# A six-stage decoder: new order in the gated attention's rounds, two convolution parts by ScalarE and GpSimd, and first-batch preparation moved to VectorE in two later stages

**Profiler page.** One profiled execution on the slowest core, in us unless ns is written; L12 is line 12 of the kernel. 1 busy time (PEld: TensorE's weight loads), 2 busy tenths in 40 slices (PEclk: granted clock), 3 DMA queues, 4 the chain that ended last, 5 costly groups with the idle time before them and its releaser, 6 DMA issues. The chain is left out here.

```text
span 3039.0 us, 40736 instructions
## 1 busy us (share of the span) xinstructions
PE 2583.7 (85%) x14766; PEld 1465.2 (48%) x14766; DVE 1788.6 (59%) x3633; ACT 1322.3 (44%) x2615; POOL 571.1 (19%) x336
## 2 busy tenths in 40 slices
PE   4789889888689489995589985999999999999687
PEld 3455555555457378884233333334434434333246
DVE  4567766676444501113476753877777777878375
ACT  1343443344133022221055761467676676677530
POOL 2210111011000322221543208033024014000000
PEclk8899999999799589997689997899999999999889
DMA  1000000000110556553132205424223322420000
GB/s 44 14 19 10 19 19 16 13 20 10 52 33 12 211 161 195 181 180 88 55 84 64 83 12 131 97 75 92 58 59 70 96 59 49 96 43 1 30 0 28
DMA packets 133155, 195.91 MB, mean 64 GB/s; under 512 B 18044, under 2 KB 111880, under 8 KB 127112
## 3 DMA queue, kind: packets, MB, share of 16 engines
q1 hardware_dynamic: 124840, 183.60, 21.4%
q0 software_dynamic: 8160, 10.26, 2.0%
HBM read 138.30 MB, written 55.53 MB: 64 GB/s over the span
## 5 line engine op out<-in xcount | busy, mean ns | idle before, releaser
L1844 DVE TENSOR_REDUCE xa_at_part<-xa_bank 128x1 f32<-128x400 f32 (+5 forms) x1280 | 638.4, 551 | 208.8 <-PE xa_bank L1773 116.2
L1936 ACT ACTIVATE xa_at_pr<-xa_bank 128x512 f32<-128x512 f32 (+4 forms) x1088 | 535.1, 562 | 218.2 <-PE xa_bank L1793 146.6
L1773 PE MATMUL xa_bank<-xa_con_k,xa_con_q 96*128 96x400 bf16 (+1 forms) x1024 | 289.5, 344 | 6.6 <-DMA xa_con_k<-con_k_parts 3.8
L1793 PE MATMUL xa_bank<-xa_con_q,xa_con_k 99*128 99x512 bf16 (+1 forms) x832 | 259.7, 384 | 15.0 <-ACT xa_at_pr L1936 14.1
L1810 PE MATMUL xa_bank<-xa_at_pr,xa_con_V 128*17 128x512 f32 (+1 forms) x1664 | 223.4, 607 | 0.1
L1773 PEld LDWEIGHTS xa_bank<-xa_con_k,xa_con_q 96*128 96x128 bf16 x1024 | 95.9, 98 | 257.0 <-issue 151.1
L1504 ACT ACTIVATE ex_hT<-ex_bank,ex_b 128x256 f32<-128x256 f32 x184 | 87.1, 473 | 294.1 <-PE ex_bank L1354 294.1
L1844 DVE TENSOR_REDUCE sa_at_part<-sa_bank 128x1 f32<-128x512 f32 x256 | 160.4, 683 | 52.8 <-PE sa_bank L1773 52.8
L1354 PE MATMUL ex_bank<-ex_xsT,ex_W 128*128 128x256 f32 x736 | 164.2, 382 | 0.9 <-DVE ex_xsT L1448 0.9
L357 POOL TENSOR_TENSOR ga_cv<-ga_cv,ga_raw 128x511 f32<-128x511 f32 (+2 forms) x48 | 55.1, 1148 | 575.7 <-ACT ga_raw L747 573.0
L1366 PE MATMUL ex_bank<-ex_W,ex_hT 128*128 128x256 f32 x736 | 162.7, 379 | 0.0
(11 more groups left out here) (423 smaller groups left out, 4715.2 us busy)
## 6 DMA issues: line engine op xcount, KB each, us to landing
ex_W<-in_ex_w SPq DMA_DIRECT2D x46, 1024.0 KB, 7.1
con_k_parts<-xa_parts SPq DMA_DIRECT2D x24, 400.2 KB
xa_con_k<-con_k_parts SPq DMA_DIRECT2D x16, 600.4 KB, 8.1
ga_w<-in_ga_w SPq DMA_DIRECT2D x16, 448.0 KB
xa_con_k<-con_k_parts SPq DMA_DIRECT2D x16, 400.2 KB, 9.7
sa_q_parts<-sa_parts SPq DMA_DIRECT2D x48, 128.0 KB
sa_sa_q<-sa_q_parts SPq DMA_DIRECT2D x16, 384.0 KB, 3.8
own_q_parts<-xa_parts SPq DMA_DIRECT2D x48, 128.0 KB
```

The source lines that it names most:

```text
L1773: mm = pe.matmul(dst[:, 0:N], c.kind.q[c.u][0:Heads.ROWS, h, t * P:(t + 1) * P], c.kind.k[c.u][0:Heads.ROWS, h, at:at + N], start=True, st ...
L1793: mm = pe.matmul(dst[0:kn, 0:hi - lo], c.kind.k[c.u][0:Heads.FULL, 2 * pp + a, at:at + kn], c.kind.q[c.u][0:Heads.FULL, 2 * pp + a, lo:hi] ...
L1844: top = dve.reduce_max(self.part[i % 2][:, t, h, chunk:chunk + 1], self.side_bank(self.plan.index[unit])[:, 0:N], axis=AX)
L1936: act.activation(self.pr[0:kn, pair % self.PROBS, a, 0:hi - lo], self.bank[0:kn, one % self.SCORES, 0:hi - lo], ACT.Exp, scale=self.SCALE) ...
```

**Timings so far.**

| what | value |
|---|---|
| median of three runs | 3038.45 us (3037.21 to 3042.21) |
| the profiled execution's own time | 3040.87 us |
| its span | 3039.0 us |
| busy: TensorE, VectorE, ScalarE, GpSimd | 85%, 59%, 44%, 19% |
| from one round of the gated attention to the next (GpSimd's first convolution add, 614.54 to 658.74 us) | 44.2 us |
| start of self-attention's work on GpSimd, its first scores | 1437.74 us, 1510.21 us |
| start of cross-attention's work on GpSimd, its first scores | 1822.24 us, 1884.13 us |

**Reference program.**

```python
qkv = jnp.concatenate([x @ Wq, x @ Wk, x @ Wv], axis=-1)
pad = jnp.pad(qkv, ((0, 0), (KW - 1, 0), (0, 0)))
conv = sum((pad[:, i:i + Tx, :] * Wconv[:, i] for i in range(KW)))
qkv = jax.nn.silu(conv)
q, k, v = jnp.split(qkv, [HQ * HK, HQ * HK + HKV * HK], axis=-1)
...
k = k / (jnp.linalg.norm(k, axis=-1, keepdims=True) + EPS)
...
d = jnp.exp(gt)[..., None, None]
Hkk = d * Hkk + kt[..., :, None] * kt[..., None, :]
Hkv = d * Hkv + kt[..., :, None] * vt[..., None, :]
xq = qt
for _ in range(N_CHEB):
    xq = qt - CHEB_DAMP * jnp.einsum('bhk,bhkl->bhl', xq, Hkk)
ot = jnp.einsum('bhk,bhkv->bhv', xq, Hkv)
...
o = o * alpha[..., None]
o = o * jax.lax.rsqrt(jnp.mean(o * o, axis=-1, keepdims=True) + EPS) * norm_w
return o.reshape(Bx, Tx, HQ * HV) @ Wo
```

**Modification.** In the gated attention, query part 0 is convolved as part 1 was: ScalarE writes four scaled copies, GpSimd adds three of them to the first. TensorE projects parts 2, 3 and 1, then transposes the normalized output of the round before, and projects part 0 after that. ScalarE names its SiLU table ahead of the copies. The products and the exponential for the decay Ed come after the first half of the decays Dm. The second product Xs of a pass is taken after the first two Wm of the next pass.

In self-attention the squares, norms and splits of batch 0 move from GpSimd to VectorE, each half split as soon as it is made, and ahead of batch 1's preparation. In cross-attention the first of batch 0's four splits moves to VectorE, and GpSimd fills the context's key buffers after the second. Where a waiting count changed with the order, only the new one is shown or it is left out.

```diff
+        taps, tap1 = sb("taps", [P, 4, KW]), sb("tap1", [P, 2, KW])
...
+        cv, raw = sb("cv", [P, 4, T]), sb("raw", [P, 2, KW - 1, T])
...
                 def convolve(n):
-                    for lag in range(1, KW):
-                        pool.wait_ge(s_first, n * (KW + 1) + lag + 2)
-                        if lag > 1:
-                            pool.wait_ge(s_olag, n * (KW - 2) + lag - 1)
-                        pool.tensor_tensor(cv[:, 1, lag:], cv[:, 1, lag:], raw[:, lag - 1, 0:T - lag], ALU.add)\
-                            .then_inc(s_olag if lag < KW - 1 else s_other, 1)
+                    for m in (1, 0):
+                        for lag in range(1, KW):
+                            pool.wait_ge(s_first, n * 2 * KW + (1 - m) * KW + lag + 1)
+                            if lag > 1:
+                                pool.wait_ge(s_olag, (n * 2 + 1 - m) * (KW - 2) + lag - 1)
+                            pool.tensor_tensor(cv[:, m, lag:], cv[:, m, lag:], raw[:, m, lag - 1, 0:T - lag],
+                                               ALU.add).then_inc(s_olag if lag < KW - 1 else s_other, 1)
...
+                def project(n, b, parts):
                     pe.wait_ge(s_w, n * 16 + 16)
-                    for m in (2, 3, 0, 1):
+                    for m in parts:
...
-                    pe.wait_ge(s_x, n + PRIMED)
-                    for c in range(TT):
-                        for i in range(2):
-                            mm = pe.matmul(
-                                Eps[:, c, i, :],
-                                halves[:, c * G4 + 2 * i:c * G4 + 2 * i + 2, :].rearrange("p a f -> p (a f)"),
-                                Gn[:], start=True, stop=True)
-                    mm.then_inc(s_E, 1)
-                    pe.wait_ge(s_conv, n * 3 + 3 + PRIMED)
-                    pe.wait_ge(s_first, n * (KW + 1) + KW + 1)
+                    pe.wait_ge(s_conv, n * 2 + 2 + PRIMED)
+                    pe.wait_ge(s_first, n * 2 * KW + 2 * KW)
                     for cc in range(2):
+                        if cc == 1:
+                            pe.wait_ge(s_x, n + PRIMED)
+                            for c in range(TT):
+                                for i in range(2):
+                                    mm = pe.matmul(
+                                        Eps[:, c, i, :],
+                                        halves[:, c * G4 + 2 * i:c * G4 + 2 * i + 2, :].rearrange("p a f -> p (a f)"),
+                                        Gn[:], start=True, stop=True)
+                            mm.then_inc(s_E, 1)
...
-                def out(n):
-
+                def turn(n):
                     pe.wait_ge(s_on, n + 1)
                     for h in range(2):
                         for c in range(TT):
                             pe.transpose(bank[:, 4 + h, c * P:(c + 1) * P],
                                          on[:, c, 2 * h:2 * h + 2, :].rearrange("p a f -> p (a f)"),
                                          k.ident[:]).then_inc(s_oT, 1)
+
+                def out(n):
...
-                        project(n + 1, b)
+                        project(n + 1, b, (2, 3, 1))
+                        turn(n)
+                        project(n + 1, b, (0,))
                         out(n)
...
+                            if r and cc:
+                                dve.wait_ge(s_X, n * 4 + 2 * r)
+                                dve.tensor_tensor(Xs[:, 2:4], X1[:, 2:4], Ed[:, 2:4], ALU.mult).then_inc(s_Xs, 1)
...
-                            dve.wait_ge(s_X, n * 4 + 2 * r + cc + 1)
-                            lo = max(1, 2 * cc)
-                            dve.tensor_tensor(Xs[:, lo:2 * cc + 2], X1[:, lo:2 * cc + 2], Ed[:, lo:2 * cc + 2],
-                                              ALU.mult).then_inc(s_Xs, 1)
+                            if cc == 0:
+                                dve.wait_ge(s_X, n * 4 + 2 * r + 1)
+                                dve.tensor_tensor(Xs[:, 1], X1[:, 1], Ed[:, 1], ALU.mult).then_inc(s_Xs, 1)
...
-                    if following:
-                        for lag in range(1, KW):
-                            convolve(n + 1, lag, 2)
...
-                def first(n):
+                def first(n, m):
                     act.wait_ge(s_t, n * 32 + 32)
-                    for m in range(2):
-                        act.wait_ge(s_proj, n * 4 + 3 + m + PRIMED)
-                        act.activation(cv[:, m, :], bank[:, m, :], ACT.Identity,
-                                       scale=tap1[:, KW - 1:KW] if m else taps[:, 0, KW - 1:KW]).then_inc(s_first, 1)
-                    later(n, 1)
-
-                def later(n, lag):
-                    act.activation(raw[:, lag - 1, :], bank[:, 1, :], ACT.Identity,
-                                   scale=tap1[:, KW - 1 - lag:KW - lag]).then_inc(s_first, 1)
+                    act.wait_ge(s_proj, n * 4 + 4 - m + PRIMED)
+                    act.activation(cv[:, m, :], bank[:, m, :], ACT.Identity,
+                                   scale=tap1[:, m, KW - 1:KW]).then_inc(s_first, 1)
+
+                def later(n, lag, m):
+                    act.activation(raw[:, m, lag - 1, :], bank[:, m, :], ACT.Identity,
+                                   scale=tap1[:, m, KW - 1 - lag:KW - lag]).then_inc(s_first, 1)
...
-                    for at, m in enumerate((2, 3, 0, 1)):
+                    for m in (2, 3, 1, 0):
...
-                    act.wait_ge(s_E, n + 1)
-                    act.activation(Ed[:].rearrange("p c i t -> p (c i t)"),
-                                   bank[:, 6:8, :].rearrange("p a n -> p (a n)"), ACT.Exp).then_inc(s_Ee, 1)
                     for cc in range(2):
+                        if cc == 1:
+                            act.wait_ge(s_E, n + 1)
+                            act.activation(Ed[:].rearrange("p c i t -> p (c i t)"),
+                                           bank[:, 6:8, :].rearrange("p a n -> p (a n)"), ACT.Exp).then_inc(s_Ee, 1)
...
+                def convolve(n):
+                    later(n, 2, 1)
+                    later(n, 3, 1)
+                    first(n, 0)
+                    for lag in range(1, KW):
+                        later(n, lag, 0)
+                    silus(n)
...
                 def following(n):
+                    act.preload_act_table_set(SILU)
                     act.wait_ge(s_silu, n * 4)
-                    first(n)
+                    first(n, 1)
+                    later(n, 1, 1)
...
                         following(n + 1)
                         turned(n)
-                        later(n + 1, 2)
-                        later(n + 1, 3)
-                        silus(n + 1)
+                        convolve(n + 1)
...
         elif kind == "sums":
+            if n == 0:
+                self.squared(dve, at, 0)
             dve.wait_ge(self.s_pool, n * self.POOL + 1)
             dve.reduce_sum(self.ss[:], self.sq[:].rearrange("p t (a f) -> p t a f", f=HD), axis=AX)\
                .then_inc(self.s_ss, 1)
+            if n == 0:
+                self.normed_parts(dve, 0)
+        elif kind == "split":
+            self.split(dve, at, n, u)
...
+    def squared(self, eng, at, n):
+
+        at.freed(eng, ("prep", n, self.TURN + self.QK - 1))
+        eng.tensor_tensor(self.sq[:], self.qk[:], self.qk[:], ALU.mult).then_inc(self.s_pool, 1)
+    def normed_parts(self, eng, n):
+
+        qk, sq = self.qk, self.sq
+        eng.wait_ge(self.s_rs, n + 1)
+        eng.tensor_tensor(sq[:].rearrange(by_head, f=HD), qk[:].rearrange(by_head, f=HD),
+                          bc(self.rs[:].unsqueeze(3), [P, TT, 2 * H, HD]), ALU.mult).then_inc(self.s_pool, 1)
+        eng.wait_ge(self.s_pool, n * self.POOL + 2)
+        eng.tensor_tensor(sq[:], sq[:], bc(self.nw[:].unsqueeze(1), [P, TT, 2 * D]), ALU.mult)\
+
+    def scaled(self, eng, at, n):
+        self.squared(eng, at, n)
+        self.normed_parts(eng, n)
+
...
+    def split(self, eng, at, n, half):
+
+        full, parts = self.full, self.parts
+        if n:
+            eng.wait_ge(self.stored[half], n * (16 * Split.STORES))
+        f = full[:, 2 * half:2 * half + 2, :]
+        first = n * self.POOL + 3 + 4 * half
+        at.freed(eng, ("prep", n, self.TURN + self.QK + self.V + 2 * half + 1))
+        eng.tensor_tensor(parts[:, half, 0], f, ones, ALU.mult).then_inc(self.s_pool, 1)
+        eng.wait_ge(self.s_pool, first + 1)
+        eng.tensor_tensor(f, f, parts[:, half, 0], ALU.subtract).then_inc(self.s_pool, 1)
+        eng.wait_ge(self.s_pool, first + 2)
+        eng.tensor_tensor(parts[:, half, 1], f, ones, ALU.mult).then_inc(self.s_pool, 1)
+        eng.wait_ge(self.s_pool, first + 3)
+        eng.tensor_tensor(parts[:, half, 2], f, parts[:, half, 1], ALU.subtract).then_inc(self.s_pool, 1)
...
-        head = (prep.first(0) + prep.values(0) + [("sums", 0, 0)] + prep.first(1) + prep.normed(0) + prep.values(1)
-                + [("sums", 1, 0)])
+        normed = prep.normed(0)
```

(136 more changed lines are left out.)

15 lines of the change are left out of this document (5 added, 10 removed).

**After the run.** New time over old: 0.9819, so faster.

The changed kernel took 2984.62 us (2982.52 to 2987.56), the kernel before 3039.8 us beside it (medians of four executions each): a ratio of 0.9819, with a 95% interval from 0.9802 to 0.9836, or 55 us less. Its profiled execution took 2985.43 us, with a span of 2983.5 us.

A forecast was written before the change was run, and what follows sets the result against it. It argued from three stretches, with ScalarE becoming the serial chain at the gated attention's turn: 38 us from the rounds, 11 from self-attention's head, 13 from cross-attention's, 62 us in all, giving 2976 us, 2950 to 3004 eight times in ten.

The forecast's parts named there:

- the wait that was to go at the turn of a round: Gated attention, turn of a round: ScalarE idles 1.55 us on VectorE's three taps before the two query SiLUs.
- VectorE ends last at the turn, on three taps behind the addition to x: Gated attention: VectorE runs three taps of the first query part (2.31 us) after adding the output to x.
- a round gains 2.4 us, 38 us in all: Gated attention, sixteen rounds: earlier second SiLU, earlier decay exponential and later Xs save 2.4 us a round, about 38 us.
- the last SiLU 1.55 us sooner: Gated attention, turn of a round: the second query SiLU ends near 133.0 instead of 134.55, with ScalarE the serial chain.
- 0.3 us for Ed: Gated attention round: exponentiating the first decay half ahead of Ed saves about 0.3 us more.
- 0.35 us in each of two passes: Gated attention round: the later place of the second Xs product saves about 0.35 us in each of two passes.
- GpSimd is done half a microsecond sooner than ScalarE: Gated attention, turn of a round: GpSimd's adds are done half a microsecond sooner than the second SiLU, near 133.0.
- self-attention's first scores come about 11 us earlier: Self-attention's head: batch 0's squares, norms and splits on VectorE bring first scores about 11 us earlier; VectorE's queue then limits.
- cross-attention's first scores come about 13 us earlier: Cross-attention's head: with GpSimd's longest fill (16.50 us) moved behind a split, first scores come about 13 us earlier.
- VectorE crawling beside GpSimd: Both heads, part of the slower case: VectorE's splits crawl, heads gain nothing; 16 us more, 3054 us; slower 0.04.

**Why the prediction was right, and where its sum was off.**

The forecast was 2976 us, with a range from 2950 to 3004 us; 2984.6 us lies inside it. The direction held, and so did the wait that was to go at the turn of a round, where one round ends and the next begins. But the rounds were sized too small, because the new order of a round's outer steps had no term; both later heads were sized too large; and the clock in one stage was in no term. That these errors nearly cancelled is luck.

**The main cause.** The rounds of the gated attention went from 44.2 to 40.9 us at full clock, and the part up to that stage's end from 799.80 to 750.64 us, 49 of the 55 us. With only the gated attention changed, the kernel took 0.9827 of the time before; with everything, 0.9819. Of the 3.3 us of a round, the taps that left VectorE gave 1.33 us and the new orders 1.97 us, as the rounds of four kernels show:

| what a round has of the change | us | step |
|---|---|---|
| nothing | 44.20 | |
| the outer order (output transposed ahead of the last projection, SiLU table named early, part 1's SiLU ahead of part 0's) | 43.30 | -0.90 |
| and part 0's taps off VectorE, onto ScalarE and GpSimd | 41.97 | -1.33 |
| and the inner orders (first Dm ahead of Ed, second Xs later) | 40.90 | -1.07 |

Three of these rounds ran at full clock. In the second, a granted clock of 0.50 stood on the decay products, but it cost nothing visible, since from the last SiLU to the score products this round took 6.55 us, as the kernel before did. That kernel also kept Ed's products ahead of the decay products, so the step of 1.33 us holds their move as well; with the three taps alone put back on VectorE the last SiLU came 1.36 us later, which leaves little for that move.

**That VectorE ends last at the turn, on three taps behind the addition to x: held.** Removing them was worth 1.33 us a round. With the taps put back alone, ScalarE waited 2.23 us for them and the last SiLU ended 1.36 us later.

**That a round gains 2.4 us, 38 us in all (the last SiLU 1.55 us sooner, 0.3 us for Ed, 0.35 us in each of two passes): too small.** These terms themselves add up to 2.55 us. The gain of the SiLU was the mis-sized one: it came 2.26 us sooner (14.95 us after the first projection, from 17.2 us). The taps gave 1.36 us of that, less than the 1.55 us of the sum. The other 0.90 us is the outer order, which the sum put at nothing: with the taps on VectorE and all the rest of the new order, the last SiLU ended after 16.31 us. There the addition to x ended after 13.42 us and not 13.81 us, and only one SiLU (0.63 us) stood at the end instead of two (1.15 us), because part 1's ran while ScalarE waited. From the last SiLU to the score products it was 0.5 us and not 0.3 us; each of the two passes gained 0.25 us and not 0.35 us.

**That GpSimd is done half a microsecond sooner than ScalarE: wrong.** ScalarE waited 0.57 us for GpSimd's sixth add ahead of the last SiLU. GpSimd's adds, 7.16 us from the first scaled copy on, now end last at the turn, and TensorE waited 1.58 us for the copy of the decays' input that stands behind them in GpSimd's queue, as it had waited 1.61 us for VectorE's taps before.

**That self-attention's first scores come about 11 us earlier: 8.9 us.** VectorE's own queue was the next limit, as forecast. VectorE had split the first batch 43.7 us into the stage, where GpSimd had needed 66.2 us. But the second batch's projections stand ahead of the first scores in TensorE's order; they began 50.4 us into the stage, behind VectorE's normalization of that batch, and TensorE went from them into the scores without a wait. The second batch's squares still run on GpSimd (3.60 us) with VectorE's sums (2.29 us) behind them and ahead of the first maxima. Its stage gained 6.8 us against the kernel before, and 9.8 us against a kernel with the old heads.

**That cross-attention's first scores come about 13 us earlier: 5.6 us, the step that failed most.** The normalization got away from GpSimd's long fill as forecast (7.03 to 2.83 us). But the split moved to VectorE met GpSimd's split of the same moment: two of its products took 4.29 and 4.65 us. With GpSimd made to wait until VectorE was done they took 1.76 us, and the first scores came another 4.0 us earlier. That makes 9.6 us; the forecast gave no terms for its 13 us, and no run shows where the other 3.4 us were to come from. The prediction had named VectorE crawling beside GpSimd only as a way to a slower kernel; it did happen, in this one head.

The Trainium skill states on the page "SBUF — State Buffer", section "Who interferes with whom", that a VectorE instruction with two SBUF inputs contends with a GpSimd instruction that reads SBUF, and that one with at most one SBUF input, outside the two-port modes, does not. This case agrees: the splits have two SBUF inputs and slowed down, while the taps that read PSUM took 2.69 us for four beside three GpSimd adds before and 2.70 us beside six after.

**Not in the sum: the context stage, 4.3 us longer.** Its program is the same, and it took 187.07, 187.42 and 187.10 us in three kernels and 191.31 to 191.81 us in the other five. In the changed kernel one stretch of 10 us, with TensorE busy throughout, stood at a granted clock of 0.51, about the lower of its two levels, 1.2 GHz of 2.4. With the new gated attention but the old heads, the same program up to there, the same stretch, 50.2 us into the stage, had 0.87. First the changed kernel, then that one (busy time and count of TensorE, its weight loads, VectorE, ScalarE and GpSimd, then the clock):

```profile
800.84:810.84 10.00, 10.00 (x27) 6.15 (x26) 0.00 (x0) 0.95 (x2) 0.00 (x0) 0.51 0.00 0
797.42:807.42 10.00, 10.00 (x41) 6.55 (x40) 2.10 (x2) 1.26 (x3) 0.00 (x0) 0.87 0.15 46
```

So this is a loss by the clock, which the same program had in one execution and not in another, and not a cost of the change.

So 38 + 11 + 13 us forecast became 49 + 7 + 3.5 us, less 4.3 us: the rounds gave more than was summed, and the two heads less than half of theirs.

**What to carry to other kernels.**

Where several engines share the end of a round, look for work that sits behind an event it doesn't need (the taps behind the output's addition) and move it; then place what has its inputs early into the wait that remains, which was worth as much here as the move (0.9 and 1.1 us beside 1.3 us). Before work goes from GpSimd to VectorE to run side by side, see whether both read two operands from SBUF: here, one after the other, VectorE was done 5.4 us earlier into the stage and GpSimd only 1.1 us later than with both at once. Earlier first scores are no measure of a stage's gain (8.9 us gave 6.8 us, 5.6 us gave 3.5 us, and 4.0 us gave 5.9 us), and small gains are read by stage and with the granted clock beside them, since an unchanged stage differed by 4 us with the clock.

**What the runs showed of the hardware.**

- VectorE and GpSimd blocked each other for whole products where both read two operands from SBUF, in cross-attention's first split. VectorE's third product began at 1791.03 and ended at 1795.32, that is 1.76 us behind 1793.56, close to where GpSimd's first ended (1793.71); GpSimd's second ended 3.07 us behind VectorE's third. One after the other, with GpSimd made to wait, they took 1.76 and 3.23 us.
- A low clock can repeat with a loop. With the taps put back alone, TensorE was busy 1.09 of 4.00 us ahead of the decay products, and the next 4.00 us ran at 0.50 in the rounds of that execution: 44.35 us a round where about 42.3 us was summed; the executions of that kernel lay 35 us apart, of which only this one was traced.
- A low clock can cost nothing. With the outer order alone, TensorE's decay products ran at 0.50 from 222.00 to 224.00, but ScalarE's table load and exponentials ran meanwhile without a wait, and from the last SiLU to the score products it took 6.55 us, as at full clock in the kernel before. In the round ahead of it ScalarE waited 1.14 us for the decay products, and that round took 44.0 us instead of 43.3 us.
- A switch of ScalarE's table cost its 1.28 us and nothing visible behind it: in the changed kernel a SiLU ended at 213.94, the load ran from 213.95, and the next function began at 215.25.
